# Embedding stage of an audio tower: tiles 4 to 15 evicted by ScalarE and biased by GpSimd, weights fetched ahead of the constants

### What does this kernel compute?

```python
h = layernorm(einsum('bnp,pd->bnd', patches, W) + b) * gamma + beta
# attention: bitlinear(x, w) norms x over a whole sample, rounds it per row to int8,
# and multiplies by w rounded to -1, 0, 1 at the scale mean(abs(w))
x = _layernorm(h)
q, k, v = (_bitlinear(x, w) for w in (w_q, w_k, w_v))
h = h + _bitlinear(softmax(q @ k.T * SCALE) @ v, w_o)
# experts: softmax gate, the two best of eight, relu(x @ w1 + b1) @ w2 + b2
h = h + ffn(_layernorm(h))
```

### Which lines change?

The weights' transfer is issued before that of the constants. VectorE still evicts and biases tiles 0 to 3. Tiles 4 to 15 are copied from PSUM to X by ScalarE, and GpSimd adds the bias in place in X. All four order strings of the stage are new: the weight steps w0 to w3 come earlier on VectorE, and the token moments a2 of the third part move from round -1 of the attention to the embedding stage, with b2 in their place. `lay_ones(0)` still follows GpSimd's start string.

```diff
-PE_START = "p0 p1 p2 p3 p4 p5 p6 p7 p8 w0 d0 p9 p10 p11 p12 p13 p14 p15 d1 s0".split()
-ACT_START = "f0 g0".split()
-DVE_START = """p0 p1 p2 p3 a0 p4 p5 b0 c0 p6 p7 w0 d0 a1 p8 e0 p9 b1 c1 f0 p10 w1 d1 p11 g0 p12 w2 w3 p13 s0 h0
-    p14 p15 r0""".split()
-POOL_START = "a0 c0 a1 e0 c1".split()
+PE_START = "p0 p1 p2 w0 p3 p4 p5 p6 p7 p8 d0 p9 p10 p11 p12 p13 p14 s0 p15 d1".split()
+ACT_START = "p4 p5 p6 p7 p8 p9 p10 p11 f0 p12 p13 g0 p14 p15".split()
+DVE_START = "p0 p1 w0 p2 w1 p3 a0 w2 b0 c0 w3 d0 a1 e0 b1 f0 c1 g0 d1 s0 a2 h0 r0".split()
+POOL_START = "p4 p5 a0 p6 p7 c0 p8 p9 p10 a1 e0 p11 p12 c1 p13 p14 p15 a2".split()
...
-DVE_WITHIN = {-2: "e1", -1: "f1 a2", 0: "g1 b2 c2", ...
+DVE_WITHIN = {-2: "e1", -1: "f1 b2", 0: "g1 c2", ...
-POOL_WITHIN = {-2: "e1", -1: "a2", 0: "c2", 2: "e2 a3", 3: "c3", 5: "e3"}
+POOL_WITHIN = {-2: "e1", 0: "c2", 2: "e2 a3", 3: "c3", 5: "e3"}
...
+            eng.dma_start(AW, attn_w).then_inc(s_attn_w_in, 16)
             eng.dma_start(CO[:, :], const_in).then_inc(s_const_in, 16)
-            eng.dma_start(AW, attn_w).then_inc(s_attn_w_in, 16)
...
             def weight_sums(q):
                 pe.wait_ge(s_abs_sums, 1)
+                pe.wait_ge(s_const_in, 16)
...
-            pe.wait_ge(s_biased, TILES)
+            pe.wait_ge(s_biased, DVE_BIAS)
+            pe.wait_ge(s_embed_taken, TILES - DVE_BIAS)
...
+            def take_embedded(t):
+                act.wait_ge(s_embedded, t + 1)
+                nc.scalar.activation(X[:, t, :], psE[t % 4], ACT.Copy).then_inc(s_embed_taken, 1)
...
+            def add_bias(t):
+                pool.wait_ge(s_embed_taken, t - DVE_BIAS + 1)
+                pool.tensor_tensor(X[:, t, :], X[:, t, :], ROWS[:, 0, :], ALU.add).then_inc(s_biased_pool, 1)
...
             def token_moments(q):
-                dve.wait_ge(s_biased, QT * (q + 1))
+                if q == 0:
+                    dve.wait_ge(s_biased, DVE_BIAS)
+                else:
+                    dve.wait_ge(s_biased_pool, QT * (q + 1) - DVE_BIAS)
```

More of the change, by code:

```diff
@@ L77 @@
 DRAIN = (0, 1, 2)
+DVE_BIAS = 4
 DVE_HEADS, POOL_HEADS = 2, 5
 XPB = 4
-PE_START = "p0 p1 p2 p3 p4 p5 p6 p7 p8 w0 d0 p9 p10 p11 p12 p13 p14 p15 d1 s0".split()
-ACT_START = "f0 g0".split()
-DVE_START = """p0 p1 p2 p3 a0 p4 p5 b0 c0 p6 p7 w0 d0 a1 p8 e0 p9 b1 c1 f0 p10 w1 d1 p11 g0 p12 w2 w3 p13 s0 h0
-    p14 p15 r0""".split()
-POOL_START = "a0 c0 a1 e0 c1".split()
+PE_START = "p0 p1 p2 w0 p3 p4 p5 p6 p7 p8 d0 p9 p10 p11 p12 p13 p14 s0 p15 d1".split()
+ACT_START = "p4 p5 p6 p7 p8 p9 p10 p11 f0 p12 p13 g0 p14 p15".split()
+DVE_START = "p0 p1 w0 p2 w1 p3 a0 w2 b0 c0 w3 d0 a1 e0 b1 f0 c1 g0 d1 s0 a2 h0 r0".split()
+POOL_START = "p4 p5 a0 p6 p7 c0 p8 p9 p10 a1 e0 p11 p12 c1 p13 p14 p15 a2".split()
 PE_WITHIN = {1: "s1 d2", 4: "d3", 5: "s2", 8: "s3"}
 ACT_WITHIN = {-1: "f1", 0: "g1", 3: "f2", 4: "g2", 6: "f3", 7: "g3"}
-DVE_WITHIN = {-2: "e1", -1: "f1 a2", 0: "g1 b2 c2", 1: "h1 s1 d2", 2: "r1 e2 a3", 3: "f2 b3 c3", 4: "g2 d3", 5: "h2 s2 e3", 6: "r2 f3",
+DVE_WITHIN = {-2: "e1", -1: "f1 b2", 0: "g1 c2", 1: "h1 s1 d2", 2: "r1 e2 a3", 3: "f2 b3 c3", 4: "g2 d3", 5: "h2 s2 e3", 6: "r2 f3",
               7: "g3", 8: "h3 s3", 9: "r3"}
-POOL_WITHIN = {-2: "e1", -1: "a2", 0: "c2", 2: "e2 a3", 3: "c3", 5: "e3"}
+POOL_WITHIN = {-2: "e1", 0: "c2", 2: "e2 a3", 3: "c3", 5: "e3"}
 AFTER_ATTENTION = """c0 c1 c2 d0 d1 c3 d2 e0 d3 e1 f0 f1 g0 e2 e3 f2 g1 h0 f3 g2 t0 h1 o0 h2 g3 t1 x0 o1 t2 h3 y0 x1 o2
@@ L297, in build @@
         s_biased = sem("biased")
+        s_embed_taken = sem("embed_taken")
+        s_biased_pool = sem("biased_pool")
         s_part_sums = sem("part_sums")
@@ L428, in embed @@
                 pe.wait_ge(s_xp_in[t % XPB], 16 * (t // XPB + 1))
-                free(pe, s_biased, t - 3)
+                free(pe, s_biased, min(t - 3, DVE_BIAS))
+                free(pe, s_embed_taken, t - 3 - DVE_BIAS)
                 for k in range(5):
@@ L680, in to_int_range @@
                 return step
-            follow(ACT_START, {"f": norm("batch", H), "g": to_int_range(0, QT)})
+            def take_embedded(t):
+                act.wait_ge(s_embedded, t + 1)
+                nc.scalar.activation(X[:, t, :], psE[t % 4], ACT.Copy).then_inc(s_embed_taken, 1)
+            follow(ACT_START, {"p": take_embedded, "f": norm("batch", H), "g": to_int_range(0, QT)})
             def turned(t, u):
@@ L816, in _ @@
             pool.wait_ge(s_const_in, 16)
-            follow(POOL_START, roots)
+            pool.wait_ge(s_rows_in, 16)
+            def add_bias(t):
+                pool.wait_ge(s_embed_taken, t - DVE_BIAS + 1)
+                pool.tensor_tensor(X[:, t, :], X[:, t, :], ROWS[:, 0, :], ALU.add).then_inc(s_biased_pool, 1)
+            follow(POOL_START, {**roots, "p": add_bias})
             lay_ones(0)
```

### Where does the old version spend its time?

One profiled execution on the slowest core, in us unless ns is written; L12 is line 12 of the kernel. 1 busy time (PEld: TensorE's weight loads), 2 busy tenths in 40 slices (PEclk: granted clock), 3 DMA queues, 4 the chain that ended last, 5 costly groups with the idle time before them and its releaser, 6 DMA issues.

```text
span 531.5 us, 11767 instructions
## 1 busy us (share of the span) xinstructions
PE 429.1 (81%) x3808; PEld 384.1 (72%) x3809; DVE 265.2 (50%) x704; ACT 180.9 (34%) x521; POOL 244.1 (46%) x295
## 2 busy tenths in 40 slices
PE   5986476979941468028999999999999999999991
PEld 4875354767731257017999999999999999999991
DVE  1797999898886872893222333222333222333210
ACT  1003445677617222000333323333323333323330
POOL 1033585778614210084255554455554455554422
PEclk9998567899965566558999999999999999999996
DMA  8549700000063125910021212221211211211210
GB/s 315 160 130 410 297 2 4 1 3 4 2 217 101 39 81 151 313 39 21 23 41 21 37 28 39 39 39 23 37 30 34 39 36 30 35 35 33 31 17 0
DMA packets 25179, 39.05 MB, mean 73 GB/s; under 512 B 3229, under 2 KB 19229, under 8 KB 24893
## 3 DMA queue, kind: packets, MB, share of 16 engines
q1 hardware_dynamic: 18044, 29.85, 16.6%
q0 software_dynamic: 7104, 8.79, 9.5%
HBM read 30.64 MB, written 8.91 MB: 74 GB/s over the span
## 4 chain that ended last, share of the span: by engine, by line
PE 63%; DVE 24%; issue 5%; ACT 3%; POOL 3%; DMA 1%; SPq 0%; DVEq 0%; POOLq 0%; ACTq 0%
PE PS L620 25%; PE PS L628 23%; DVE ST L888 4%; PE PS L431 2%; PE PS L526 2%; PE PS L574 2%; PE PS L609 2%; DVE SM L922 2%; DVE H L981 1%; PE PS L481 1%; PE PS L506 1%; ACT W L704 1%; POOL X L827 1%; PE PS L598 1%; ACT X L670 1%
## 5 line engine op out<-in xcount | busy, mean ns | idle before, releaser
L620 PEld LDWEIGHTS PS<-XGT,H 128*128 128x128 f32 x1184 | 137.9, 192 | 3.4 <-issue 1.6
L620 PE MATMUL PS<-XGT,H 128*128 128x128 f32 x1184 | 138.3, 275 | 1.2 <-ACT XGT L746 1.2
L845 POOL DMA_INDIRECT out<-Y,SIDX x37 | 85.4, 2307 | 106.0 <-issue 85.0
L1211 DVE TENSOR_TENSOR Y<-PS,B 128x256 f32<-128x256 f32 x37 | 15.7, 424 | 165.5 <-PE PS L628 165.5
L746 ACT ACTIVATE XGT<-PS 128x256 f32<-128x256 f32 x37 | 14.2, 383 | 189.5 <-PE PS L609 189.5
L628 PE MATMUL PS<-W,HT 128*128 x304 | 68.8, 379 | 0.0
L628 PE MATMUL PS<-W,QI 128*128 x288 | 65.1, 379 | 0.0
L628 PEld LDWEIGHTS PS<-W,HT 128*128 128x128 f32 x304 | 56.4, 190 | 6.9
L1219 DVE COPY H<-W 128x2048 f32 x37 | 45.3, 1227 | 31.5 <-PE PS L620 19.7
L628 PEld LDWEIGHTS PS<-W,QI 128*128 128x128 f32 x288 | 53.3, 190 | 6.5
L810 POOL TENSOR_TENSOR SM<-SM,CO 128x4 f32<-128x4 f32 x20 | 21.3, 1069 | 77.4 <-DVE SM L895 77.4
(11 more groups left out here) (161 smaller groups left out, 540.1 us busy)
## 6 DMA issues: line engine op xcount, KB each, us to landing
W<-in_w SPq DMA_DIRECT2D x16, 1024.0 KB, 11.3
W<-in_xp SPq DMA_DIRECT2D x16, 320.0 KB, 2.9
normed_rows<-X SPq DMA_DIRECT2D x4, 512.0 KB, 3.0
out<-H SPq DMA_DIRECT2D x4, 480.0 KB, 7.5
W<-in_attn_w SPq DMA_DIRECT2D x1, 1024.0 KB, 10.0
B<-in_b SPq DMA_DIRECT2D x1, 1024.0 KB, 19.7
W<-in_wt SPq DMA_DIRECT2D x1, 640.0 KB, 3.8
XG<-normed_rows,SIDX POOLq DMA_INDIRECT x37, 2.8
```

The lines of the kernel that those rows point to most:

```text
L620: last = mm(psH[u][half][:, h, :], WB[:, u, k, c:c + P], XGT[:, u, k, :], start=k == 0, stop=k == KC - 1)
L845: pool.indirect_dma_start(out_rows, bass.IndirectOffsetOnAxis(ap=SIDX[:, 1, u:u + 1], axis=0), Y[:, u, :], None, bounds_check=B * NP - 1, ...
```

### How fast was the old version?

| | us |
|---|---|
| median of 3 runs | 535.25 |
| profiled execution, its own time | 533.4 |
| its span | 531.5 |
| VectorE busy | 265.2 (50%) |
| TensorE matmul busy | 429.1 (81%) |
| GpSimd busy | 244.1 (46%) |
| ScalarE busy | 180.9 (34%) |

### Did it help?

New time over old: 1.0187, so slower.

The changed kernel took 545.65 us (median of 4 runs, 544.59 to 547.82) against 536.05 us for the kernel before (median of 4). The ratio of the two is 1.0187, 95% interval 1.014 to 1.0234. (It is not quite that of the two medians, 1.0179.

The account below looks back on a forecast made before the run. The prediction took a chain through VectorE to bound the kernel until the first attention tile. Attention 6.5 us later, less 3.5 us of moved moments, made it 3 us slower: 538.0 us, range 534.0 to 541.0.

Parts of the forecast that it names:

- the weights' sums: Embedding, TensorE: waits for the sums, which need the constants (about 14 us), so tile 3 ends near 19.2 us instead of 17.3.
- the batch mean: Embedding, TensorE: tile 9 stands behind the batch mean of part 0, expected near 32.3 us.
- two roots queued behind tiles 5 and 10: Embedding, GpSimd: first root done near 25.7 us, second near 39; VectorE waits for both.
- tile 15 stands behind the scales: End of embedding: VectorE lays out the scales near 47.6 us; tile 15 is embedded near 50.7, biased near 51.8.
- the ones columns: End of embedding, GpSimd: twelve copies behind tile 15's bias and the third root, ready near 56.3 us; called the worst wait.
- The gain from the moved moments: First attention rounds: the third part's moments, 3.5 us on the chain, move ahead of the attention, shortening these rounds by that.
- the sum for the first attention tile: Start of attention on TensorE: stepped through to near 56.4 us instead of 49.9, 6.5 us later.
- 2.15 us for every tile: Embedding on TensorE: each tile was stepped through at 2.15 us.
- VectorE's and GpSimd's steps at their old length: Embedding: with durations as before, moved moments finish near 51.2 us, first rounding near 52 and third root near 52.8.
- The ones columns at 3.50 us: End of embedding, GpSimd: twelve copies taken at 3.50 us as before, from the third root near 52.8 to 56.3.
- The alternative on the other side: Embedding: roots without waits, tile 15 near 46 us, ones near 51.6; 1.7 us later less 3.5 us gives 533.5 us.

### Why the direction was right and the size more than three times too small

**The main cause is the order strings, not the sharing out of the work alone.** With every eviction, add and moved moment left as changed and only the orders of TensorE, ScalarE and GpSimd put right (batch mean behind tile 10, scales behind tile 15, roots ahead of tiles that come later), the kernel took 536.75 us, ratio 1.0013 to the kernel before, against 545.65 us, ratio 1.0187, for the change: the orders cost 1.74%, 9.3 us. The second cause is GpSimd's bias adds: left out, they save 0.89%, 4.8 us, in the changed orders and 0.95%, 5.1 us, in the right ones. Without both costs the rest of the change gains: 531.24 us, ratio 0.9918, about 4.4 us. No run splits this gain among the evictions that left VectorE, the moved moments and the transfers' order. (That -4.4, 5.1 and 9.3 come to the whole follows from how they are taken; the test is that the adds' share is the same in both orders, within the intervals.)

**The waits were foreseen, and all of them were there, but the largest was too short.** I had said that TensorE would wait for the weights' sums and, behind tile 8, for the batch mean, and that VectorE would wait for two roots queued behind tiles 5 and 10; that tile 15 stands behind the scales was in the sum though not in words, and the ones columns were to end last. The trace after shows TensorE waiting 2.0, 5.3 and 3.4 us, VectorE 1.7 and 5.6 us, and the chain ending in tile 15, its bias, a root and the ones. For the mean my own times gave a wait of 2.3 us (tile 8 embedded near 30.0, mean near 32.3), and it was 5.3. Putting the roots alone ahead of later tiles brought 540.47 us, about half of the loss.

**The gain from the moved moments held, where it can be read.** I took 3.5 us off the first rounds. The product of the second attention tile came 15.4 us behind the first attention tile before, and 12.2 us after: 3.2 us. How much of it reaches the ranking is less sure. From the first attention tile to the first ranking product the profiled executions took 167.3 us before and 164.3 after, but of seven kernels with the moments moved four took 164.0 to 164.4 and three 166.6 to 167.1. Those three had a granted clock of 0.83 in place of 1.00 in the stretch 50 to 60 us behind the first attention tile, and of 0.56 to 0.59 in place of 0.80 to 0.83 at 140 to 150 us. So a single pair of profiles can be off by some 2.6 us.

**The step that failed is the sum for the first attention tile: 56.4 us forecast, 65.08 measured.** I had walked through the stage with every duration as it was before. Two terms were sized too small and one too large:

- *2.15 us for every tile.* Behind each of its three waits TensorE's granted clock was 0.50 to 0.58, and the tile took 1.8 to 2.1 us more: the three stretches of 8.28, 6.16 and 4.28 us on the chain are 3, 2 and 1 tiles, for which 2.15 each gives 6.45, 4.30 and 2.15. That is 5.8 us. With idle products filling the waits the clock stayed at 1.00 in all three, the attention began at 59.27, and the kernel took 543.21 us, ratio 1.0118. I wrote down the waits and left out what they do to the tile behind them. The Trainium skill, "TensorE: Matmul & The Clock Gate", section "What's actually happening", says that a gate halves TensorE's clock by how busy the engine has lately been; by that rule, the trace agrees, with 1.00 before the waits and 0.57, 0.58 and 0.50 in the tiles behind them. It is not so behind every wait: with the adds left out the clock was 1.00 behind one of 2.7 us, and with the roots moved behind one of 3.5 us.
- *VectorE's and GpSimd's steps at their old length.* I had counted the adds as time on GpSimd alone. On the changed kernel's chain two norm steps of four tiles took 2.1 us instead of 1.67, three 128x4 steps 0.6 instead of 0.16, the add of tile 5 took 1.47 instead of 0.73 and a root 1.67 instead of 1.02: 3.7 us. The root is not the adds' doing; it took 1.65 without them too, beside a VectorE step on the weights. In the right orders VectorE's chain from the first moments to the first rounding took 31.4 us with GpSimd's adds and 27.0 without: 4.4 us. A 128x4 instruction went from 156 to 461 ns on average, a 128x256 one from 481 to 598. The Trainium skill, "SBUF — State Buffer", section "Who interferes with whom", states that a VectorE instruction with two SBUF inputs contends with a GpSimd instruction that reads SBUF. By that rule the trace agrees: the 128x256 step, two of whose inputs are full tiles in SBUF, took 482 ns in the middle of its range and 961 at worst beside the adds, and never over 485 without them.
- *The ones columns at 3.50 us.* With VectorE at rest they took 1.65 us, which gave 1.85 back.

5.8 + 3.7 - 1.85 = 7.65 us, of the 8.7 us that the sum was short. Some 0.7 us of the rest lies in the small products right ahead of two of the slow tiles: from their start to the tile's it took 0.42 and 0.98 us, and 0.22 and 0.51 in the kernel with the roots moved. The split is read from one execution.

**The alternative on the other side did not come about.** I had given 533.5 us to the case that the roots come without waits. With the roots put right alone it was 540.47; with all orders right, 536.75. The adds kept even that from being a gain.

**What stays open** is when the clock falls. It fell behind waits of 2.0, 3.4 and 5.3 us in the changed kernel and 5.2 us in the one with tile 15 ahead of the scales, and not behind waits of 1.3 us in three other kernels, 1.8 us with all orders right, 1.6 and 2.7 us without the adds and 3.5 us with the roots moved. Each kernel has one profiled execution, so these may differ from run to run. The timed runs spread: 537.2 to 543.0 us in the ten with only the roots moved, 534.9 to 537.7 in the ten with all orders right. Idle products were tried only once. The order of the transfers was not tested by itself.

### What carries over to other kernels?

When small steps of a latency chain share an in-order queue with a stream of tiles, place each by the time it is asked for, not by its number: a root one tile too late holds its consumer for that tile's whole path. Do not take work off a busy engine by giving it to a neighbour that slows it: twelve adds on GpSimd, most of them 0.7 to 0.8 us, cost the chain on VectorE 4.4 us, about as much as the twelve evictions of 0.33 to 0.42 us that they replaced. And in a forecast, a wait put on TensorE may bring a slower tile behind it: give that its own term, here 1.8 to 2.1 us, and a chance. Before a small difference between two profiles is read as the change's, see whether the granted clock differs where the work is the same.

### What did the runs show of the hardware that was not expected?

- An embedding tile of 2.15 us took 4.0, 4.0 and 4.3 us behind waits of 2.0, 5.3 and 3.4 us, at a granted clock of 0.57, 0.58 and 0.50. Idle products in the waits kept it at 1.00. In other kernels it stayed at 1.00 behind waits of 2.7 and 3.5 us.
- One of VectorE's 128x4 steps took 461 ns on average with GpSimd's 128x256 adds in the kernel and 156 ns without them; each that met an add took 0.6 to 0.7 us. Its moments of four tiles, which read one tile each, took 1.40 to 1.41 us with and without. It works both ways: GpSimd's add took 0.73 us alone and 1.47 us when it began beside a VectorE step on whole weights.
- Twelve 128x16 copies on GpSimd took 3.50 us beside a busy VectorE and 1.65 us beside one at rest.
- The attention rounds, with the same work, took 164.0 to 164.4 us in four profiled executions and 166.6 to 167.1 in three, with lower granted clocks in two stretches.
